# A state-space layer: D*x summed in PSUM by TensorE, and the gate applied by VectorE

**Profile.** The page is one execution under the profiler, slowest core; times in us unless marked ns, Lnnn a source line. Parts: engine busy times, 40 slices in busy tenths (PEclk is TensorE's granted clock), DMA queues, the critical chain, the costliest instruction groups (busy, mean ns, idle before and its releaser), DMA issues. The chain is left out here.

```text
span 9161.4 us, 113555 instructions
## 1 busy us (share of the span) xinstructions
PE 7671.9 (84%) x24979; PEld 3520.1 (38%) x24979; DVE 7071.3 (77%) x9886; ACT 5026.4 (55%) x9545; POOL 4670.0 (51%) x2830
## 2 busy tenths in 40 slices
PE   4888878888888788887687999999787888788878
PEld 1333333333333333333232444444354444544435
DVE  3999999999999999997565888888513888488841
ACT  3555555555555555555102555555515888488851
POOL 0888888888888888885374000000001555255510
PEclk7999999999999999999898999999897888688889
DMA  2222222222222222222001000000043222222205
GB/s 86 88 93 91 94 93 93 92 91 93 94 92 94 91 93 93 93 93 90 10 0 46 10 10 1 10 1 1 3 147 110 72 75 76 74 72 76 75 3 184
DMA packets 365974, 642.25 MB, mean 70 GB/s; under 512 B 43338, under 2 KB 111510, under 8 KB 352822
## 3 DMA queue, kind: packets, MB, share of 16 engines
q1 hardware_dynamic: 365622, 638.61, 21.2%
HBM read 591.49 MB, written 46.99 MB: 70 GB/s over the span
## 5 line engine op out<-in xcount | busy, mean ns | idle before, releaser
L1076 POOL TENSOR_TENSOR m_seen<-m_state,m_c_wide 128x1024 f32<-128x1024 f32 x1024 | 2405.9, 2355 | 555.6 <-DVE m_state L984 533.4
L752 PE MATMUL m_y_ps<-m_seen,k_ident 128*128 128x512 f32 x4096 | 2098.8, 636 | 1.9 <-POOL m_seen L1076 1.9
L860 ACT ACTIVATE m_fade_ps<-m_dt,m_decay 128x512 f32<-128x512 f32 x2051 | 1396.3, 688 | 1163.5 <-DVE m_state L984 1157.5
L984 DVE TENSOR_TENSOR_SCAN m_state<-m_fade_ps,m_carried,m_driven 128x512 f32<-128x512 f32 x1536 | 1886.8, 1266 | 91.7 <-ACT m_fade_ps L860 91.7
L752 PEld LDWEIGHTS m_y_ps<-m_seen,k_ident 128*128 128x128 f32 x4096 | 794.1, 199 | 841.8 <-issue 774.0
L1536 ACT ACTIVATE at_weight<-at_score_ps,at_below 128x512 f32<-128x512 f32 x1024 | 703.5, 687 | 644.4 <-PE at_score_ps L1474 523.3
L959 DVE TENSOR_TENSOR m_driven<-m_dtu,m_b_ps 128x1024 f32<-128x1024 f32 x768 | 919.4, 1204 | 16.3 <-DVE m_state L984 12.5
L741 PE MATMUL m_b_ps<-m_bc,m_pick 128*128 128x512 bf16 x770 | 302.8, 400 | 583.2 <-DVE m_driven L959 582.5
L1561 DVE TENSOR_TENSOR at_w_low<-at_weight,at_w_high 128x512 f16<-128x512 f32 x1024 | 727.4, 710 | 35.2
L984 DVE TENSOR_TENSOR_SCAN m_state<-m_fade_ps,m_carried,m_pooled 128x512 f32<-128x512 f32 x512 | 633.0, 1267 | 48.3 <-ACT m_fade_ps L860 45.7
L1068 POOL TENSOR_TENSOR m_pooled<-m_dtu,m_b_copy 128x1024 f32<-128x1024 f32 x256 | 602.7, 2354 | 9.2 <-DMA m_b_copy<-rows_dram 9.0
(11 more groups left out here) (511 smaller groups left out, 14499.6 us busy)
## 6 DMA issues: line engine op xcount, KB each, us to landing
m_c_wide<-rows_dram SPq DMA_DIRECT2D x1027, 256.0 KB, 3.2
m_b_copy<-rows_dram SPq DMA_DIRECT2D x257, 256.0 KB, 4.0
f2x_ring<-in_L_ffn_weight SPq DMA_DIRECT2D x32, 1024.0 KB, 5.8
sf_wide<-sf_rows SPq DMA_DIRECT2D x32, 1024.0 KB, 4.4
sb_wide<-sb_rows SPq DMA_DIRECT2D x32, 1024.0 KB, 4.4
f3x_ring<-in_L_ffn_weight SPq DMA_DIRECT2D x32, 1024.0 KB, 5.6
normed_dram<-ln_normed SPq DMA_DIRECT2D x97, 256.0 KB, 2.0
m_normed<-normed_dram SPq DMA_DIRECT2D x66, 256.0 KB, 3.5
```

The lines of the kernel that those rows point to most:

```text
L752: nc.tensor.matmul(y_ps[h][:], const.ident[:], seen[:, n % AHEAD, h, :], start=False, stop=(n == NS - 1)).then_inc(y_done, 1)
L860: nc.scalar.activation(fade_ps[k % BANKS][:], dt[v][:, h, :], ACT.Exp, scale=decay[:, h, n:n + 1]).then_inc(fade_done, 1)
L984: nc.vector.tensor_tensor_scan(state[:, n % AHEAD, h, :], fade_ps[(2 * n + h) % BANKS][:], source, carried[v][:, h, n:n + 1], ALU.mult, AL ...
L1076: nc.gpsimd.tensor_tensor(seen[:, n % AHEAD, :, :], state[:, n % AHEAD, :, :], c_wide[:, n % AHEAD, :].unsqueeze(1).to_broadcast([CH, HALV ...
```

**Old kernel.**

| what | value |
|---|---|
| time, median of 3 (range) | 9153.32 us (9152.64 to 9159.05) |
| profiled execution, its own time | 9163.12 us |
| its span in the trace | 9161.4 us |
| forward pass, from 7061 to 7860 us | TensorE busy 690.46, VectorE 663.12, ScalarE 650.55, GpSimd 434.90 of 799 us; granted TensorE clock 0.84 of full |
| reversed pass, from 7880 to 8680 us | TensorE busy 685.14, VectorE 630.59, ScalarE 622.45, GpSimd 398.35 of 800 us; granted clock 0.83 |

**Task.**

```
z, xbc, dt = split(x @ in_proj)
xbc = silu(conv4(xbc) + conv_b);  xh, Bm, Cm = split(xbc)
y   = ssd(xh, dt, A, Bm, Cm) + xh * D          # D: one value for each head of 64 channels
yg  = y * silu(z)
yn  = yg * rsqrt(mean(yg * yg) + eps) * norm_w
return yn @ out_proj
```

**Modification.** A matrix with D on its diagonal (`skip_diag`, one for each half) is made once. For every chunk and half, a matmul of it with x opens the sum in `y_ps`, ahead of the matmul of the old state. VectorE then multiplies `y_ps` by the gate as it moves y to SBUF, so that `skip` waits for the gate's Silu and signals `gated`; GpSimd's `gates` and the semaphore `skipped` are gone.

```diff
+        skip_diag = part.sb("skip_diag", [CH, HALVES, CH])
+        diag_done = part.sem("diag_done")
...
                     if u == 0:
-                        pe.wait_ge(skipped, LEAD + HALVES * t)
+                        pe.wait_ge(gated, LEAD + HALVES * t)
                         pe.wait_ge(state_kept, LEAD + t + 1)
...
                     for p in range(HALVES):
-                        nc.tensor.matmul(y_ps[p][:, cols], state[:, p, :], c_fade[u][:, p, :], start=True, stop=False)
+                        nc.tensor.matmul(y_ps[p][:, cols], skip_diag[:, p, :], xs[k][:, p, cols], start=True, stop=False)
+                        nc.tensor.matmul(y_ps[p][:, cols], state[:, p, :], c_fade[u][:, p, :], start=False, stop=False)
...
+                pe.wait_ge(diag_done, HALVES)
...
                     z(0)
-                    act.wait_ge(skipped, LEAD + HALVES * (r - 1))
+                    act.wait_ge(gated, LEAD + HALVES * (r - 1))
...
                 def skip(t, r, k):
 
+                    dve.wait_ge(silu_done, LEAD + SILUS * (r + 1))
                     for n in range(HALVES):
...
-                        nc.vector.scalar_tensor_tensor(out=y[:, n, :], in0=xs[k][:, n, :], scalar=d_skip[:, n:n + 1],
-                                                       in1=y_ps[n][:], op0=ALU.mult, op1=ALU.add).then_inc(skipped, 1)
+                        nc.vector.tensor_tensor(y[:, n, :], y_ps[n][:], gate[k][:, n, :], ALU.mult).then_inc(gated, 1)
...
+                for h in range(HALVES):
+                    nc.vector.tensor_scalar(skip_diag[:, h, :], const.ident[:], d_skip[:, h:h + 1], None, ALU.mult
+                                            ).then_inc(diag_done, 1)
...
-                def gates(t, k):
-                    pool.wait_ge(silu_done, LEAD + SILUS * (t + 1))
-                    for n in range(HALVES):
-                        pool.wait_ge(skipped, LEAD + HALVES * t + n + 1)
-                        nc.gpsimd.tensor_tensor(y[:, n, :], y[:, n, :], gate[k][:, n, :], ALU.mult).then_inc(gated, 1)
...
-                    if before:
-                        gates(t - 1, 1 - k)
...
-                gates(NT - 1, 1)
```

More of the change, by code:

```diff
@@ L2192, in build_ssd @@
          mix_exp, mix_done, added, cb_done, turned, xdt_done, xdd_done, b_tok_done,
-         gap_done, c_exp, c_fade_done, y_done, state_new, state_done, skipped, gated, squared, square_added, log_done, rstd_done,
+         gap_done, c_exp, c_fade_done, y_done, state_new, state_done, gated, squared, square_added, log_done, rstd_done,
          normed, state_kept) = sems = part.sems(
@@ L2196, in build_ssd @@
             "mix_exp mix_done added cb_done turned xdt_done xdd_done b_tok_done "
-            "gap_done c_exp c_fade_done y_done state_new state_done skipped gated squared square_added log_done rstd_done "
+            "gap_done c_exp c_fade_done y_done state_new state_done gated squared square_added log_done rstd_done "
             "normed state_kept")
```

**After the run.** New time over old: 0.9967, so close to no change.

The changed kernel takes 9125.85 us, median of 7 runs (9118.45 to 9129.53), against 9153.32 us before (9149.73 to 9159.05, 7 runs). The ratio is 0.9967, with a 95% interval of 0.9957 to 0.9978: 27.5 us less, a third of a per cent. The profiled execution has a span of 9122.3 us. That of the kernel before, at 9163.12 us, was 10 us above its median, so the two spans are not compared, but instructions and tiles inside them.

What follows compares the result with a forecast made beforehand. No engine alone bounds a tile of about 25 us; VectorE, TensorE and ScalarE hand work on. VectorE's 1.1 us less TensorE's 0.5 gave -0.6 us a tile, -38 us over 64 tiles: 9115 us, 8 in 10 between 9060 and 9170.

Steps and rivals of the forecast that it cites:

- The shorter move of y: VectorE's two skip instructions a tile: 743 ns each would become about 679 ns, gaining 0.13 us a tile.
- The convolution step beside the product: VectorE's convolution step beside GpSimd's gate products: 1.32 us, against 1.54 us for two beside an idle GpSimd; gains about 0.55 us.
- The later convolution steps: VectorE's later convolution steps in a tile: meet less of GpSimd's work, as it runs earlier; gain 0.3 to 0.6 us.
- TensorE's price: Four added matmul pairs a tile: three chunks' fall into slack, the third chunk's lies on the path; about 0.5 us.
- VectorE's wait of 0.76 us for the transposes: At the head of a tile: VectorE waits 0.76 us for TensorE's transposes, TensorE being the later engine there.
- The way to the other side, through more time at 1.2 GHz: TensorE's lower clock more often, two pairs on the path: tile grows 1.4 us, 9243 us; slower by over 0.2%: 0.15.
- ScalarE's earlier squares: ScalarE's squares in a tile: start earlier, but ScalarE then waits for the convolution anyway; no gain counted.
- VectorE's gain: VectorE's path in a tile: shorter move and faster convolution steps together save about 1.1 us.

**Why the time fell, and why the forecast of 9115 us was close.**

The main cause of the 27.5 us is that GpSimd's gate product is gone from beside VectorE's convolution. While GpSimd ran it, VectorE's next convolution step was held: it took 1.32 us, and 0.74 us once the product was gone. With only the product put back on GpSimd the kernel took 9184.82 us, 59 us more than the changed one; with a product of two spare tiles that nobody waits for it took 9183.09 us. The diagonal matmuls take a part back: without them the kernel took 9112.93 us. From the kernel before, that makes 41 us won (7 of them by the shorter move of y, 64 x 0.11) and 13 us returned, 28 in all.

The tiles of 512 tokens, 32 in each of the two passes, show the same. In tiles with a mean granted TensorE clock of 0.93 of full, the kernel before took 24.80 us and the changed kernel without the diagonal matmuls 24.24: 0.44 us came from the first six convolution steps (6.13 to 5.69 us) and 0.11 from the move of y. With the matmuls such a tile, called common here, took 24.1 to 24.2 us. The others of the changed kernel, 10 of the 62 between the first and the last move of each pass, are long: 26.6 us at a clock of 0.81.

Point by point:

- **The shorter move of y, forecast at 0.13 us a tile.** Two moves went from 743 to 686 ns each, 0.11 us. Right.
- **The convolution step beside the product, forecast to gain 0.55 us a tile.** It went from 1.32 to 0.74 us, 0.58. Right, and the cause is contention: with spare products of the same length, whose result nobody uses, the step took 1.39 us. The Trainium skill, page "SBUF — State Buffer", section "Who interferes with whom", says that a VectorE instruction with two inputs in SBUF (the on-chip memory that the engines work from) contends with a GpSimd instruction that reads SBUF, and one with at most one SBUF input does not, outside VectorE's 2-port modes. This case agrees on both: the convolution step has two and nearly doubles, while the masking product of PSUM with SBUF took 0.67 us beside the second gate product (7502.03 to 7502.70, the product to 7502.50) and 0.68 after the change.
- **The later convolution steps, forecast to gain a further 0.3 to 0.6 us.** This step failed. With the product gone, GpSimd's next work moved up beside the next two convolution steps: the first of them began together with GpSimd's sum of squares of 1.27 us and took 1.83 us, where with the product on GpSimd it met a shorter instruction and took 1.11. The two went from 2.13 us (with the product put back on GpSimd) to 2.62 us; the three after them went from 2.68 to 2.33 us. Together that is a loss of 0.14 us. VectorE's convolutions gained 0.5 us in the first half of the tile and not 0.85 to 1.15, and a common tile got shorter by just that: 24.58 to 24.08 us.
- **TensorE's price, forecast at 0.5 us a tile.** Each of a tile's four chunks got a pair of matmuls more; three pairs were to fall into slack and the third chunk's to lie on the path. This step was mis-sized, and put in the wrong place. In a tile with a granted clock of 0.93 all four pairs are free: 24.08 us with them, 24.25 without. In a tile at 0.80 to 0.81 they cost 1.46 us (26.59 against 25.13), and the first wait that grows there is the second chunk's, 1.71 us against 0.89. In all the price is 13 us by the medians, though the intervals of the two kernels overlap, where the forecast had 32 (64 tiles at 0.5). VectorE's wait of 0.76 us for the transposes, from which the forecast took TensorE to be the later engine at the head of a tile, is likewise found only in some tiles: it stood in one with a clock of 0.87, and in those of the kernel before at 0.93 it is absent.
- **The way to the other side, through more time at 1.2 GHz.** The granted clock of the forward pass rose, 0.84 to 0.90, so this did not come about as told. Yet the clock gives back a good part of what the common tiles win: the 10 long tiles still hold about 10 us at 1.2 GHz and take 26.6 us in place of 24.1, which is 25 us; with the product put back on GpSimd 27 tiles are so.
- **ScalarE's earlier squares, forecast to bring nothing.** Right within a few us: when the squares were made to wait for a spare product, the kernel took 9138.91 us, against 9134.8 without that wait.

So the forecast sum of -0.6 us a tile (9115 us) met -0.43 (27.5 us over the 64 tiles). VectorE's gain was taken as 1.1 us and came out at about 0.6, TensorE's price as 0.5 and came out at 0.2; that the two errors partly cancelled, and the time came close, is luck.

What stays open is what makes a long tile come every second time or every fourth. It comes more often with a product of two different tiles on GpSimd, and nothing here shows why. With the added matmuls alone in the kernel before, executions of one kernel spread over 33 us (9144.91 to 9177.95), and the mean granted clock was 0.916 in the longest and 0.925 in the shortest; so the pattern does not seem to be fixed by the program alone, but only the longest of them was traced. Nor is it shown why that kernel, at 9155.22 us, is faster than the one which has the gate product on GpSimd, the same matmuls and the shorter move of y (9184.82 us); the profiles show 22 and 27 long tiles, but the first is of its slowest execution.

**What to carry to other kernels.**

An elementwise product on an idle engine isn't free when VectorE is the bound beside it: look at what VectorE's two-input SBUF instructions take with and without that engine at work, and count the difference on the path. Here a convolution step that found a GpSimd instruction at work ended 0.55 us after it, whatever its length, so the step lost what was left of that instruction. When one is removed, see what that engine does next, since its next work moves up and holds other instructions. And TensorE's price for added matmuls is to be read twice, in tiles with little time at the low clock and in tiles with much; here it was nothing at a mean clock of 0.93 and 1.5 us at 0.81.

**What was not expected.**

- A GpSimd product of a tile with itself took 1.04 us, one of two different tiles 1.26 us. The kernel took 9134.8 us with a pair of the first and 9183.09 us with a pair of the second, although the pairs differ by only 0.45 us (2.49 and 2.94 us). The difference was on VectorE's path: a common tile took 24.1 to 24.2 us with the first and 24.6 to 24.7 with the second, and 14 and 24 of 62 tiles were long.
- VectorE's convolution step beside the product is not slowed throughout but held until the first product of the pair ends. With the gate product on GpSimd, the first product ran from 7469.94 to 7471.20, its 1.26 us no longer than elsewhere, and the step, begun at 7470.37, ended at 7471.75, 0.55 us later; beside the shorter product of a tile with itself it ended 0.55 us after that one (7515.68 after 7515.13). The second product was held in turn and took 1.72 us. All 334 convolution steps of the kernel before that began after or together with a GpSimd instruction which still had over 0.2 us to run, and all 168 such steps of the changed kernel, ended 0.54 to 0.56 us after it. The Trainium skill, "SBUF — State Buffer", "Who interferes with whom", calls the port pair that the two engines share an exclusive lock. This case agrees.
- Matmuls that add nothing raised the mean granted clock of the kernel before over an execution, from between 0.911 and 0.915 to between 0.916 and 0.926, and left its time where it was (ratio 1.0000).
